# Attention output: one normalisation per sequence through a copy in SBUF, and the addition to x on GpSimd

## The diff under test

The four steps of a sequence are copied from `t1` by ScalarE, with their sums, into a new buffer `o_sb` in SBUF. After the fourth, VectorE takes all 64 reciprocals of a token row at once, and GpSimd multiplies the whole sequence by them. The product with Wo is copied by ScalarE into `o_tok_t`, and GpSimd adds it to x. For the last sequence these steps lie beside the first experts of the last mixture.

```diff
-        o_rcp = sb("o_rcp", [P, C, HG])
+        o_sb, o_rcp = sb("o_sb", [P, C, H, VW]), sb("o_rcp", [P, C, H])
...
             def to_channels(half, par):                      # TensorE
-                pe.wait_ge(out_taken, 6 * (2 * half + par) + 5)
+                pe.wait_ge(scaled, 2 * half + par + 1)
                 transposes(t1, o_tok).then_inc(out_psum, 1)
...
+            def take_tokens(half, par, t):                   # ScalarE
+                w = 2 * half + par
+                act.wait_ge(out_psum, 6 * w + t + 1)
+                if t == 0:
+                    act.wait_ge(scaled, w)
+                    settled(act)
+                nc.scalar.copy(o_sb[:, :, HG * t:HG * (t + 1), :],
+                               t1[:, :].rearrange("p (c h v) -> p c h v", c=C, h=HG)[:, :, :, 0:VW]).then_inc(out_taken, 1)
+
             def take_channels(half, par):
                 act.wait_ge(out_psum, 6 * (2 * half + par) + 5)
+                act.wait_ge(out_added, 2 * half + par)
+                settled(act)
+                nc.scalar.copy(o_tok_t[:], t1[:, :]).then_inc(out_taken, 1)
+
+            def take_output(half, par):
+                act.wait_ge(out_psum, 6 * (2 * half + par) + 6)
                 nc.scalar.copy(o_tok_t[:], t1[:, :]).then_inc(out_taken, 1)
...
                     if exists(*here):                        # ScalarE's slot
                         exponential(*here, k)
+                    if k == TOKENS_AT[t] and exists(*out_of):
+                        take_tokens(*out_of)
+                    if k == OUTPUT_AT and t == 2 and exists(*done):
+                        take_output(*done[:2])
...
-            def normalised(half, par, t):                    # VectorE
+            def reciprocals(half, par):
                 w = 2 * half + par
-                o = t1[:, :].rearrange("p (c h v) -> p c h v", c=C, h=HG)
-                dve.wait_ge(out_psum, 6 * w + t + 1)
-                nc.vector.reciprocal(o_rcp[:], o[:, :, :, DH]).then_inc(rcp_done, 1)
-                dve.wait_ge(rcp_done, STEPS * w + t + 1)
-                nc.vector.tensor_tensor(o_tok[:, :, HG * DH * t:HG * DH * (t + 1)].rearrange("p c (h d) -> p c h d", h=HG),
-                                        o[:, :, :, 0:DH],
-                                        o_rcp[:].rearrange("p c (h o) -> p c h o", o=1).to_broadcast([P, C, HG, DH]),
-                                        ALU.mult).then_inc(out_taken, 1)
-
-            def add_output(half, par):
-                w = 2 * half + par
-                dve.wait_ge(out_psum, 6 * w + 6)
-                here = x[:, bass.ds(w * C, C), :]
-                nc.vector.tensor_tensor(here, t1[:, :].rearrange("p (c d) -> p c d", c=C), here,
-                                        ALU.add).then_inc(out_taken, 1)
+                dve.wait_ge(out_taken, 6 * w + 5)
+                dve.wait_ge(scaled, w)
+                settled(dve)
+                nc.vector.reciprocal(o_rcp[:], o_sb[:, :, :, DH]).then_inc(rcp_done, 1)
...
-                    if k == OUTPUT_AT and t == 2 and exists(*done):
-                        add_output(*done[:2])
-                    if k == TOKENS_AT[t] and exists(*out_of):
-                        normalised(*out_of)
+                    if k == RECIPROCALS_AT and t == 1 and exists(*out_of):
+                        reciprocals(*out_of[:2])             # RECIPROCALS_AT = 3
...
+            def add_output(half, par):                       # GpSimd
+                w = 2 * half + par
+                here = x[:, bass.ds(w * C, C), :]
+                pool.wait_ge(out_taken, 6 * w + 7)
+                settled(pool)
+                nc.gpsimd.tensor_tensor(here, o_tok_t.rearrange("p (c d) -> p c d", c=C), here, ALU.add).then_inc(out_added, 1)
+
+            def scale_tokens(half, par):
+                w = 2 * half + par
+                pool.wait_ge(rcp_done, w + 1)
+                settled(pool)
+                nc.gpsimd.tensor_tensor(o_tok[:].rearrange("p c (h d) -> p c h d", h=H), o_sb[:, :, :, 0:DH],
+                                        o_rcp[:].rearrange("p c (h o) -> p c h o", o=1).to_broadcast([P, C, H, DH]),
+                                        ALU.mult).then_inc(scaled, 1)
...
                     causal_select(banks[:, 0:2 * T].rearrange("p (h t) -> p h t", h=2)[:, :, 0:P])
+                    if pair == 0 and t == 1 and exists(*out_of):
+                        scale_tokens(*out_of[:2])
+                    if pair == 0 and t == 3 and exists(*moved(half, par, 0, -STEPS)):
+                        add_output(*moved(half, par, 0, -STEPS)[:2])
```

More of the change, by code:

```diff
@@ L158, in build @@
         pv_psum, pv_taken = sem("pv_psum"), sem("pv_taken")
-        out_psum, out_taken, rcp_done = sem("out_psum"), sem("out_taken"), sem("rcp_done")
+        out_psum, out_taken, rcp_done, scaled = sem("out_psum"), sem("out_taken"), sem("rcp_done"), sem("scaled")
+        out_added = sem("out_added")
         stored = sem("stored")
@@ L184, in build @@
         SUMS_AT, MAX_AT, TOKENS_AT, CHANNELS_AT, OUTPUT_AT = (1, 3, 5, 7), 5, (1, 1, 7, 1), 8, 2
+        RECIPROCALS_AT = 3
         NORM_AT, XT_AT, V_AT, ROTATE_AT, FIRST_MAX_AT = 2, 5, 7, (9, 12), 14
@@ L662, in _ @@
             ffn_step(1, 0, 0, True, False,
-                     (lambda: to_tokens(*last_seq, STEPS - 1), lambda: to_channels(*last_seq), lambda: output(*last_seq)))
+                     (lambda: to_tokens(*last_seq, STEPS - 1), lambda: None, lambda: None, lambda: to_channels(*last_seq),
+                      lambda: None, lambda: output(*last_seq)))
             with pe.Fori(0, B // 2 - 1) as i:
@@ L723, in ffn_head, with ffn_body @@
                     beside[1]()
-            def ffn_body(f, g, par, has_next, has_qkv):
+            def ffn_body(f, g, par, has_next, has_qkv, beside={}):
                 s = ffn[f]
@@ L728, in ffn_body @@
                     relu(f, g, e)
+                    if e in beside:
+                        beside[e]()
                     if e == 3:
@@ L826, in slot @@
                 here, newest = (half, par, t), moved(half, par, t, MAX_STEP)
-                behind, out_of = moved(half, par, t, -1), moved(half, par, t, -2)
+                behind, out_of, done = (moved(half, par, t, -n) for n in (1, 2, 3))
                 for k in range(BANKS):
@@ L858, in _ @@
             slot(B // 2, 0, 0)
-            ffn_head(1, 0, (lambda: None, lambda: take_channels(*last_seq)))
-            ffn_body(1, 0, 0, True, False)
+            ffn_head(1, 0, (lambda: take_tokens(*last_seq, STEPS - 1),))
+            ffn_body(1, 0, 0, True, False, {3: lambda: take_channels(*last_seq), 6: lambda: take_output(*last_seq)})
             def ffn_step(g, par, has_next):
@@ L991, in ffn_step @@
                         if e == 3:
+                            if f == 1 and g + 2 == B - 1:
+                                dve.wait_ge(out_added, B)
                             token_sums(s["stat_step"], ln_f, g + 2)
@@ L1115, in first_statistics @@
             def first_statistics():
-                dve.wait_ge(out_taken, 6 + 1)
+                dve.wait_ge(out_added, 1)
                 statistics((ffn[1]["stat_step"], ln_f, 0))
@@ L1123, in _ @@
             slot(B // 2, 0, 0)
-            normalised(*last_seq, STEPS - 1)
-            ffn_step(1, 0, 0, True, False, (lambda: None, lambda: add_output(*last_seq)))
+            ffn_step(1, 0, 0, True, False, (lambda: reciprocals(*last_seq),))
             for g in range(1, B):
@@ L1230, in split_maxima @@
                 nc.gpsimd.tensor_tensor(parts[:, 2], rest, parts[:, 1], ALU.subtract).then_inc(max_split, 1)
+            def add_output(half, par):
[11 more added lines that the diff above has]
+                                        ALU.mult).then_inc(scaled, 1)
             def select(half, par, t):
+                out_of = moved(half, par, t, -2)
                 for pair in range(2):
@@ L1274, in _ @@
             window(B // 2 - 1, 1, last=True)
+            scale_tokens(B // 2 - 1, 1)
             ffn_roots(1, 1)
@@ L1279, in _ @@
                 lo_part(1, g, g % 2)
+                if g == 1:
+                    add_output(B // 2 - 1, 1)
                 if g + 1 < B:
```

## The computation

```python
x = x + 0.5 * ffn(layernorm(x))          # 8 experts, the best 2 of each token
x = x + attention(layernorm(x))          # the change acts here
x = x + 0.5 * ffn(layernorm(x))

def attention(x):                        # 16 heads of 8 channels
    q, k, v = split(x @ Wqkv.T)          # q and k are then rotated
    scores = where(causal, q @ k.T / sqrt(8), -inf)
    out = softmax(scores) @ v
    return out @ Wo.T
```

## Baseline

| | us |
|---|---|
| time, median of 3 runs | 573.32 (570.92 to 576.74) |
| the profiled execution's own time | 571.39 |
| its span in the profile | 568.9 |
| busy: TensorE matmuls | 532.5 (94%) |
| busy: VectorE | 500.3 (88%) |
| busy: ScalarE | 367.0 (65%) |
| busy: GpSimd | 241.8 (43%) |

### One profiled run, no edit

How to read it: one execution, slowest core, us unless ns; L and a number is a source line. 1 busy time by engine, 2 the same in 40 slices (tenths; PEclk the granted TensorE clock), 3 DMA queues, 4 the chain that set the end, 5 groups by cost and what they waited for, 6 DMA issues and landing times.

```text
span 568.9 us, 15103 instructions
## 1 busy us (share of the span) xinstructions
PE 532.5 (94%) x4191; PEld 332.1 (58%) x4191; DVE 500.3 (88%) x2220; ACT 367.0 (65%) x709; POOL 241.8 (43%) x494
## 2 busy tenths in 40 slices
PE   6999999999999999999989998998989999999996
PEld 3888888888853233333333333333323588888886
DVE  4899999998999999999999998999992388888876
ACT  3665567556532687777787776778778555555552
POOL 1217645764556555445454544545454311111100
PEclk8999999999999899999999998999999999999999
DMA  9600122043261222111221121111000000000001
GB/s 245 145 2 19 38 55 56 9 131 83 57 118 50 58 58 59 56 50 43 59 58 41 46 57 46 40 57 30 2 4 3 1 1 20 20 19 18 19 19 37
DMA packets 24963, 27.46 MB, mean 48 GB/s; under 512 B 6224, under 2 KB 20560, under 8 KB 24784
## 3 DMA queue, kind: packets, MB, share of 16 engines
q1 hardware_dynamic: 22544, 25.78, 17.3%
q10 hardware_dynamic: 2368, 1.12, 0.7%
HBM read 18.10 MB, written 8.39 MB: 47 GB/s over the span
## 4 chain that ended last, share of the span: by engine, by line
PE 62%; DVE 17%; issue 8%; ACT 4%; POOL 3%; ACTq 0%; DVEq 0%; POOLq 0%
PE bank L382 15%; PE bank L546 11%; DVE bank L1065 8%; PE bank L483 7%; PE bank L475 6%; PE bank L364 5%; PE bank L366 4%; PE bank L365 4%; DVE row_max L1065 4%; PE bank L556 3%; PE bank L337 2%; PE bank L566 1%; ACT prob L807 1%; DVE x L975 1%; DVE acc L975 1%
## 5 line engine op out<-in xcount | busy, mean ns | idle before, releaser
L1065 DVE CUSTOM_DVE_ANT_0 bank<-bank,mask 128x512 f32<-128x512 f32 (+3 forms) x512 | 233.9, 523 | 6.4 <-PE bank L475 6.1
L807 ACT ACTIVATE prob<-bank 128x512 f32<-128x512 f32 x320 | 181.4, 603 | 61.8 <-PE bank L483 59.1
L1213 POOL TENSOR_SCALAR_AFFINE_SELECT prob<-prob 128x256 f32<-128x256 f32 x256 | 101.2, 408 | 117.8 <-ACT prob L807 116.2
L475 PE MATMUL bank<-kst,qst 61*128 61x512 bf16 (+3 forms) x512 | 112.1, 305 | 18.7 <-DVE row_max L1065 18.1
L975 DVE SCALAR_TENSOR_TENSOR acc<-bank,weight,acc 128x128 f32<-128x128 f32 x384 | 111.2, 343 | 16.2 <-PE bank L382 13.4
L483 PE MATMUL bank<-qst,kst 64*128 64x512 bf16 (+3 forms) x512 | 106.6, 303 | 2.3 <-ACT prob L807 1.6
L382 PEld LDWEIGHTS bank<-w,hidden 128*128 128x128 f32 x768 | 100.0, 192 | 9.9 <-issue 2.2
L714 ACT ACTIVATE hidden<-bank,b 128x512 f32<-128x512 f32 x96 | 66.3, 690 | 57.5 <-PE bank L366 57.5
L382 PE MATMUL bank<-w,hidden 128*128 128x128 f32 x768 | 102.4, 276 | 0.4 <-DVE acc L975 0.4
L546 PE MATMUL bank<-prob,v_win 128*9 128x512 f32 (+3 forms) x1024 | 93.2, 438 | 2.4 <-ACT xt_a L819 2.4
L483 PEld LDWEIGHTS bank<-qst,kst 64*128 64x128 bf16 x512 | 36.4, 94 | 82.3 <-ACT prob L807 65.2
(11 more groups left out here) (108 smaller groups left out, 715.5 us busy)
## 6 DMA issues: line engine op xcount, KB each, us to landing
qk_parts_dram<-qk_parts SPq DMA_DIRECT2D x48, 128.0 KB, 2.3
qst<-qk_parts_dram SPq DMA_DIRECT2D x64, 64.0 KB
kst<-qk_parts_dram SPq DMA_DIRECT2D x32, 96.0 KB
kst<-qk_parts_dram SPq DMA_DIRECT2D x32, 64.0 KB
qst<-qk_parts_dram SPq DMA_DIRECT2D x64, 32.0 KB
out<-x SPq DMA_DIRECT2D x8, 256.0 KB, 2.3
kst<-qk_parts_dram SPq DMA_DIRECT2D x32, 32.0 KB
x<-in_x SPq DMA_DIRECT2D x2, 256.0 KB, 4.0
```

The lines of the kernel that those rows point to most:

```text
L475: yield nc.tensor.matmul(sm[S_USES[k]][:, col:col + width], qst[par][rows, h, i * P:(i + 1) * P], kst[par][rows, h, 0:width], start=True, ...
L807: nc.scalar.activation(prob[t % 2][:, k * T:(k + 1) * T], st[ST_USES[k]][:, :], ACT.Exp, scale=SCALE).then_inc(st_taken, 1)
L1065: last = nc.vector.tensor_tensor_reduce(out=scores, in0=scores, in1=mask[:, T - width:T], scale=1.0, scalar=NEG, op0=ALU.add, op1=ALU.max, ...
L1213: nc.gpsimd.affine_select(out=out, in_=out, compare_op=ALU.is_ge, fill=0.0, base=0, pattern=pattern, channel_multiplier=-1).then_inc(causa ...
```

## On the chip

Slower: a run takes 2.4% more time than it did.

The changed kernel takes 587.13 us (median of four runs, 586.22 to 587.66), the kernel before 572.33 us in the same comparison: a ratio of 1.0244, with a 95% interval from 1.0184 to 1.0303. It is slower, by 14.8 us between the medians.

The account below looks back on a forecast made before the run. The prediction took TensorE to be paced by VectorE, the engine without slack, and ScalarE. Of VectorE's net 20.4 us relief 18 us count; a quarter given back leaves 13 us gained: 560 us, range 552 to 570.

Parts of the forecast that it names:

- VectorE is the engine without slack: Attention stage, 215 to 420 us: VectorE busy 198.81 of 205.00 us, ScalarE 156.72, GpSimd 101.66.
- seven eighths of its relief: VectorE in attention: net 20.4 us spared, the last sequence's share lying in the drain, so 18 us count.
- VectorE and ScalarE pace TensorE: Attention: TensorE's weight loads waited 31.5 us for VectorE's row maxima and 51.3 us for ScalarE's exponentials, so both pace it.
- The terms for the moved work: Attention: added work of 14 us on ScalarE and 21 us on GpSimd; 2.4 us of reciprocals back on VectorE.
- ScalarE's copies: Per sequence, four copies of 144 elements at 0.28 us and one of 512 at 0.58 us; 14 us in all.
- GpSimd's operations: Two added operations of 512 elements at about 1.29 us a sequence, 21 us in all; GpSimd has that room.
- The quarter of the gain that was to be given back through ScalarE: Attention: copies between exponentials and output passing through four engines give back a quarter of 18 us, leaving 13 us gained.
- The reciprocal: VectorE, one of 64 elements a sequence: estimated at 0.3 us from 251 ns for 16 elements; eight make 2.4 us.
- The adverse case that was named: Attention: copies delay exponentials, GpSimd's longer operations delay selections and splitting of maxima; TensorE waits, about 583 us; slower: chance 0.08.

## Review

### Why the prediction was wrong

**The main cause of the slowdown is the size of GpSimd's loop, not the work moved.** With two more operations in each of its two sequences, the body of GpSimd's loop grew from 257 to 269 records (instructions in the trace, the sequencer's own included), and GpSimd then stood still for 4.8 and 4.5 us behind the two jumps back. Row maxima reached TensorE late, and the slots there (one step of four heads each) took 10.82 and 11.50 us instead of 7.94 and 9.43. With nothing but this loop written out, the changed kernel took 578.95 us instead of 587.13, which is 8.2 of the 14.8 us lost; and the kernel before took 579.33 us instead of 573.77 when 12 semaphore increments that nobody waits for were put into its loop. The prediction had no term for it: it read the durations of operations and not the length of the code. During the first stop the DMA queue with the instructions moved two packets, and none in the 5 us behind the same jump of the kernel before.

The Trainium skill, Runtime: NRT & Kernel Launch, section "Instruction fetch mechanics", says that a taken branch to a target outside the pages of instructions that an engine holds has to wait until the page has been fetched by DMA. By that rule the trace agrees: over the whole kernel the packets of instructions on that queue rose from 34 to 43, and fell to 35 with the loop written out.

**The step that failed in the forecast gain: "VectorE is the engine without slack", so that about seven eighths of its relief, 18 us, count.** VectorE was indeed busy for 198.81 of the 205.00 us from 215 to 420, and TensorE's weight loads waited 31.5 us for its row maxima (220 to 420 us). But with its normalisations and additions cut to 8 columns and no other engine given anything, the kernel took 573.35 us against 573.43, a ratio of 0.9979 (0.9938 to 1.0020), and a sequence 32.22 us instead of 32.35. VectorE, busy 10 us less, merely waited 15.3 us for TensorE's scores, and TensorE's weight loads waited as long as ever for maxima (31.2 us) and for exponentials (51.5 us against 51.3). So these waits, from which the prediction took it that VectorE and ScalarE pace TensorE, did not come from the work that was moved. Three of the four slots of a sequence keep their length to 0.03 us with VectorE relieved, and also with ScalarE's and GpSimd's added work. That leaves the order of TensorE's products and the chain in which they, the exponentials and the row maxima wait for each other; no run isolated which link of it sets the pace.

The Trainium skill, Perfetto Trace Analysis, section "Identifying the Most-Contended Engine", advises improving the engine of highest occupancy first. VectorE was busy for 97% of that stretch, ScalarE for 76% and GpSimd for 50%, and relieving VectorE brought nothing that can be measured; here the measurement decides against that advice.

**The terms for the moved work.** ScalarE's copies (306 ns measured, 0.28 us estimated) and GpSimd's operations (1.07 and 1.28 us, about 1.29 foreseen) were sized well. The quarter of the gain that was to be given back through ScalarE was not seen: three of the four slots of a sequence kept their length with this work added. The reciprocal was mis-sized: 547 ns for an estimate of 0.3 us. It also stands where TensorE waits for the maxima behind it, so the second slot of each sequence grew from 8.50 to 8.91 us. Cut to one element (158 ns), with the loop written out, it left 8.53 us, 0.39 less than with the loop written out alone, or 2.7 us in seven sequences; the kernel then took 574.49 us, a ratio of 1.0040 (1.0000 to 1.0079).

**The adverse case that was named** (about 583 us: exponentials and selections late through the added work, VectorE idle) came near in time and in VectorE's idle time, but by luck as to the time: GpSimd was late because of the stops at its jumps and not because of longer operations, and with the loop written out and the reciprocal shortened the added work cost at most 0.8%.

**What stays open.** Of the 14.8 us, 8.2 go with the loop and 2.7 with the reciprocals; another 1.3 lie between the last exponential and the first output in the trace, with the loop and without it. The other 2.6 are not accounted for; the terms come from medians of different comparisons and from single traces, so this remainder is rough. Nor does a run tell whether the length of GpSimd's loop decides or the place where it ends in GpSimd's list: the longer loops, like the shorter one, start with 192 records ahead of them.

The granted clock was at half in three places of the changed kernel's attention (stretch and length, busy time and instructions of TensorE, its weight loads, VectorE, ScalarE and GpSimd, then granted clock, DMA share and GB/s):

```profile
284.00:288.00 4.00, 3.96 (x20) 1.39 (x21) 2.15 (x10) 1.82 (x5) 0.88 (x3) 0.57 0.22 53
359.00:369.00 10.00, 8.87 (x59) 3.12 (x63) 4.86 (x21) 5.13 (x11) 5.24 (x17) 0.52 0.16 41
441.00:448.00 7.00, 6.21 (x28) 2.32 (x28) 0.00 (x0) 5.26 (x12) 2.43 (x10) 0.52 0.00 0
```

The second began when TensorE had waited for the late maxima (5.57 us busy of the 8 before). The first began before GpSimd's stop had any effect; single drops of 3.4 us at one of the jumps are seen in the traces of the kernel before, of the relieved VectorE and of the changed kernel with the loop written out too, and make a slot there about 1.6 us longer. The third stood where the last slot but one of the attention took 2.7 us more (10.66 for 7.93). It was absent with the loop written out, but also in the kernel before with the 12 increments, where GpSimd stood still as long and this slot took 7.92 us. So no run shows that the loop brings it on, and these 2.7 us, counted among the 8.2, may have another cause. The profiled run also lost 2.4 us in its first sequence of the first mixture; its granted clock was 0.51 there from 18.0 to 21.5 us, where the kernel before had 1.00, and no run shows why.

### What to carry to other kernels

Before adding instructions to an engine's loop, count what its body holds, sequencer instructions included, and look for idle time right behind each jump back: an engine with half its time free can still stop the others there. An engine at 97% busy is shown to set the pace only by a kernel in which it alone is relieved. One long instruction in a stream of short ones that another engine waits for can cost more than the same time spread out: here 0.55 us in one place cost 0.39 us a sequence, while about 2 us taken out in five places of a sequence gave back 0.13.

### What the runs showed of the hardware

- GpSimd's loop of 257 records jumped back with 0.41 us idle; with 269 records it stood for 4.5 to 5.2 us, in two different kernels. All three loops start with 192 records ahead of them, so whether the length or the place of the end decides stays open. ScalarE's loop grew from 204 to 228 records and its jump took no longer (next instruction 0.28 us behind the first jump, in both kernels).
- The stop came in two parts, at the changed kernel's first jump 2.9 us to the first instruction and 1.9 us two instructions further, and the trace put it down to a semaphore of VectorE that had long been set.
- A reciprocal of 64 elements from SBUF took 547 ns, one of 16 from PSUM 251 ns, one of a single element from SBUF 158 ns.
